# Token facts stored inside the gathered rows, expert output weights loaded during the gated layer, and state space work moved to GpSimd

**Profile.** The page is one execution under the profiler, slowest core; times in us unless marked ns, Lnnn a source line. Parts: engine busy times, 40 slices in busy tenths (PEclk is TensorE's granted clock), DMA queues, the critical chain, the costliest instruction groups (busy, mean ns, idle before and its releaser), DMA issues. The chain is left out here.

```text
span 1292.2 us, 20798 instructions
## 1 busy us (share of the span) xinstructions
PE 975.8 (76%) x7684; PEld 712.6 (55%) x7684; DVE 639.5 (49%) x1202; ACT 447.3 (35%) x791; POOL 255.9 (20%) x310
## 2 busy tenths in 40 slices
PE   1059488829999942999986478888888755999886
PEld 1059466623444432988876144545555435988875
DVE  7976346659999861333322433444434254433231
ACT  0046233439888630222221133333332221322221
POOL 1500000000000001344442212212221102444431
PEclk9579788968999985999999578878888666999998
DMA  1000230000000069011110900000000063101110
GB/s 42 0 1 0 57 152 1 0 5 1 1 0 0 1 247 389 22 33 27 30 30 7 366 27 1 2 0 0 0 0 1 1 260 153 31 30 34 34 21 4
DMA packets 20767, 64.88 MB, mean 50 GB/s; under 512 B 7933, under 2 KB 12287, under 8 KB 15712
## 3 DMA queue, kind: packets, MB, share of 16 engines
q1 hardware_dynamic: 14400, 53.50, 10.7%
q0 software_dynamic: 6016, 10.47, 3.2%
q10 hardware_dynamic: 288, 0.07, 0.0%
HBM read 55.39 MB, written 10.45 MB: 51 GB/s over the span
## 5 line engine op out<-in xcount | busy, mean ns | idle before, releaser
L975 PE MATMUL gatec_s_ps<-gatec_e,gatec_diag 64*64 64x512 f32 x1024 | 119.1, 604 | 22.2 <-DVE gatec_diag L887 22.2
L938 ACT ACTIVATE gatec_e<-gatec_e 128x2048 f32<-128x2048 f32 x64 | 120.1, 1907 | 23.7 <-DVE gatec_e L879 23.1
L1422 ACT ACTIVATE moe1c_hid<-moe1c_h_ps,moe1c_wa 128x128 f32<-128x128 f32 x192 | 54.7, 368 | 166.8 <-PE moe1c_h_ps L1512 166.8
L1422 ACT ACTIVATE moe0c_hid<-moe0c_h_ps,moe0c_wa 128x128 f32<-128x128 f32 x184 | 52.4, 368 | 170.3 <-PE moe0c_h_ps L1512 170.3
L1512 PE MATMUL moe0c_h_ps<-moe0c_xt,moe0c_wa 128*128 128x128 f32 x736 | 91.7, 286 | 14.1 <-DMA moe_w_all<-f_w 13.5
L1512 PEld LDWEIGHTS moe0c_h_ps<-moe0c_xt,moe0c_wa 128*128 128x128 f32 x736 | 91.3, 202 | 15.8 <-issue 14.7
L451 PE MATMUL s4b_prod<-s4b_vd,s4b_cw 128*64 128x64 f32 x1024 | 60.9, 226 | 50.1 <-DVE s4b_cw L416 50.1
L1524 PE MATMUL moe1c_y_ps<-moe_w_all,moe1c_hid 128*128 x384 | 90.0, 389 | 8.4 <-ACT moe1c_hid L1422 4.9
L1751 DVE TENSOR_REDUCE attn_qk<-attn_s_ps 128x4 f32<-128x512 f32 x64 | 58.4, 955 | 74.4 <-PE attn_s_ps L1928 74.1
L1512 PEld LDWEIGHTS moe1c_h_ps<-moe1c_xt,moe1c_wa 128*128 128x128 f32 x768 | 91.8, 196 | 2.9 <-issue 1.8
L1512 PE MATMUL moe1c_h_ps<-moe1c_xt,moe1c_wa 128*128 128x128 f32 x768 | 92.2, 280 | 1.2 <-DVE moe1c_xt L1368 1.2
(11 more groups left out here) (425 smaller groups left out, 1666.5 us busy)
## 6 DMA issues: line engine op xcount, KB each, us to landing
moe_w_all<-f_w SPq DMA_DIRECT2D x17, 1024.0 KB, 26.6
tower_w_all<-f_w SPq DMA_DIRECT2D x9, 1028.0 KB, 16.8
moe_w_all<-f_w SPq DMA_DIRECT2D x8, 1028.0 KB, 14.9
gate_ab<-a_neg SPq DMA_DIRECT2D x1, 4096.0 KB, 12.3
rows<-tower_h SPq DMA_DIRECT2D x2, 2048.0 KB, 7.4
tower_h<-h_mid SPq DMA_DIRECT2D x1, 1536.0 KB, 10.6
moe_b_all<-f_b SPq DMA_DIRECT2D x1, 1152.0 KB, 11.7
s4a_xt<-x SPq DMA_DIRECT2D x1, 1024.0 KB, 5.4
```

The lines of the kernel that those rows point to most:

```text
L938: nc.scalar.activation(part, part, ACT.Exp).then_inc(e_ready, 1)
L975: last = mm(s_ps[par][to, r, cols], lhs[of], rhs[of, cols], start=start, stop=stop)
L1422: nc.scalar.activation(hid[:, par, m], h_ps[par][:, m], gelu, bias=wa[:, par, DC * FF + m:DC * FF + m + 1]).then_inc(hid_ready, 1)
```

**Old kernel.**

| what | value |
|---|---|
| time, median of 3 runs | 1289.04 us (1287.17 to 1289.6) |
| the profiled execution: its time / its span | 1294.7 us / 1292.2 us |
| TensorE busy | 975.8 us (76%) |
| VectorE busy | 639.5 us (49%) |
| ScalarE busy | 447.3 us (35%) |
| GpSimd busy | 255.9 us (20%) |
| mean granted clock of TensorE | 0.864 |

**Computes.**

```python
# state space kernel
dtA = A * dt[:, None]
dA = (1.0 + dtA / 2) / (1.0 - dtA / 2)
C_term = C * B[None]
V = exp(log(dA)[:, :, None] * arange(L))            # powers of dA
h = 2.0 * einsum('chn,hnl->chl', C_term, V).real
# gated layer
h = h + gated(layernorm(h), ...)
# first expert layer: one expert per token, scaled by its route probability
t = layernorm(h)
routes = argmax(t @ switch_w + switch_b)
y = gelu(t @ w1[e] + b1[e]) @ w2[e] + b2[e]         # e = routes of the token
h = h + y * route_prob_max[:, None]
# attention, then the second expert layer with capacity and fallback expert
h = h + attention(layernorm(h), ...)
h = h + moe(layernorm(h), ...)
```

**Patch.** The tile of token rows grows from 256 to 260 elements a row. The last four hold the row's facts, and rows and facts are stored to DRAM with one transfer, issued by ScalarE when the facts are ready, instead of rows at the layer's start and facts later. A block is gathered with one indirect transfer instead of two; four gathers instead of three are issued ahead, and in the loop the gather of block j+4 stands before the scatter of block j, where before the gather of block j+3 came, and then the scatter of block j. In the first expert layer, seven of the eight experts' second weights are loaded during the gated layer, into the memory of its two large tiles, each as two token tiles of it are done with; the first up product no longer waits for the second weights, only the first down product does. In the state space stage GpSimd makes the coefficients (the factor 2 moves into ScalarE's copies), and of the last doubling of the larger table VectorE makes three quarters of the groups and GpSimd one quarter.

```diff
@@ -229,10 +232,14 @@
             t4 = sb("t4", [P, NG, NHI // 2])
             squared = sem("squared")
 
-            def double(eng, e, made, one, total, a, b, re, im_, m, k):
-
-                dr, di = spread(d_re[:, k, :], 2, m), spread(d_im[:, k, :], 2, m)
-                a, b = a[:, :, 0:m], b[:, :, 0:m]
+            coefficients = sem("coefficients")
+            sixteenth = sem("sixteenth")
+            BY_DVE = 3 * NG // 4
+
+            def double(eng, e, made, one, total, a, b, re, im_, m, k, gs=slice(0, NG)):
+
+                dr, di = spread(d_re[:, k, gs], 2, m), spread(d_im[:, k, gs], 2, m)
+                a, b, re, im_ = a[:, gs, 0:m], b[:, gs, 0:m], re[:, gs], im_[:, gs]
                 new_r, new_i = re[:, :, m:2 * m], im_[:, :, m:2 * m]
                 e.tensor_tensor(a, re[:, :, 0:m], dr, ALU.mult).then_inc(made, one())
                 e.tensor_tensor(b, im_[:, :, 0:m], di, ALU.mult).then_inc(made, one())
...
@@ -277,9 +284,23 @@
                     pool.wait_ge(masked, total())
                     nc.gpsimd.memset(w_im[:, :, 0:1], 0.0).then_inc(masked, one())
                     pool.wait_ge(masked, total())
+                    pool.wait_ge(loaded[1], 32)
+                    g = nc.gpsimd
+                    xr, xi = xt[:, :, :, 0], xt[:, :, :, 1]
+                    br, bi = spread(bt[:, :, 0], 1, NB), spread(bt[:, :, 1], 1, NB)
+                    g.tensor_tensor(cr[:], xr, bi, ALU.mult).then_inc(coefficients, 1)
+                    g.tensor_tensor(ci[:], xi, br, ALU.mult).then_inc(coefficients, 1)
+                    g.tensor_tensor(c1[:], xr, br, ALU.mult).then_inc(coefficients, 1)
+                    g.tensor_tensor(c2[:], xi, bi, ALU.mult).then_inc(coefficients, 1)
+                    pool.wait_ge(coefficients, 4)
+                    g.tensor_tensor(ci[:], ci[:], cr[:], ALU.add).then_inc(coefficients, 1)
+                    pool.wait_ge(coefficients, 5)
+                    g.tensor_tensor(cr[:], c1[:], c2[:], ALU.subtract).then_inc(coefficients, 1)
                     pool.wait_ge(squared, 1)
                     for k in range(3):
                         double(pool, nc.gpsimd, masked, one, total, s3, t4, w_re, w_im, 1 << k, 5 + k)
+                    pool.wait_ge(sixteenth, 1)
+                    double(pool, nc.gpsimd, masked, one, total, s1, t2, v_re, v_im, 16, 4, slice(BY_DVE, NG))
 
                 @block.tensor
                 def _(pe):
...
@@ -342,25 +364,13 @@
                     v.scalar_tensor_tensor(da[:, 1, :], tm[:, 1, :], 2.0, tm[:, 5, :], op0=ALU.mult,
                                            op1=ALU.mult).then_inc(da_ready, 1)
 
-                    dve.wait_ge(loaded[1], 32)
-                    xr, xi = xt[:, :, :, 0], xt[:, :, :, 1]
-                    br, bi = spread(bt[:, :, 0], 1, NB), spread(bt[:, :, 1], 1, NB)
-                    v.scalar_tensor_tensor(c1[:], xr, 2.0, br, op0=ALU.mult, op1=ALU.mult).then_inc(made, one())
-                    v.scalar_tensor_tensor(c2[:], xi, 2.0, bi, op0=ALU.mult, op1=ALU.mult).then_inc(made, one())
-                    v.scalar_tensor_tensor(cr[:], xr, 2.0, bi, op0=ALU.mult, op1=ALU.mult).then_inc(made, one())
-                    v.scalar_tensor_tensor(ci[:], xi, 2.0, br, op0=ALU.mult, op1=ALU.mult).then_inc(made, one())
-                    dve.wait_ge(made, total())
-                    v.tensor_tensor(ci[:], ci[:], cr[:], ALU.add).then_inc(made, one())
-                    dve.wait_ge(made, total())
-                    v.tensor_tensor(cr[:], c1[:], c2[:], ALU.subtract).then_inc(c_ready, 1)
-
                     dve.wait_ge(turned, 1)
                     v.tensor_copy(d_re[:, 0, :], t_ps[:, 0, :]).then_inc(made, one())
                     v.tensor_copy(d_im[:, 0, :], t_ps[:, 1, :]).then_inc(c_ready, 1)
                     v.memset(v_re[:, :, 0:1], 1.0).then_inc(made, one())
                     v.memset(v_im[:, :, 0:1], 0.0).then_inc(made, one())
                     dve.wait_ge(made, total())
-                    dve.wait_ge(c_ready, 2)
+                    dve.wait_ge(c_ready, 1)
 
                     def square(k):
                         a, b = s1[:, :, 0], t2[:, :, 0]
...
@@ -375,8 +385,10 @@
                     for k in range(7):
                         square(k)
                     dve.sem_inc(squared, 1)
-                    for k in range(5):
+                    for k in range(4):
                         double(dve, v, made, one, total, s1, t2, v_re, v_im, 1 << k, k)
+                    dve.sem_inc(sixteenth, 1)
+                    double(dve, v, made, one, total, s1, t2, v_re, v_im, 16, 4, slice(0, BY_DVE))
 
         with ExitStack() as ctx3:
             sb, ps, sem = memory(nc, ctx3, "s4b")
...
@@ -531,13 +543,13 @@
     return mean, rstd
 
 
-def gated_layer(nc, h, ident, w_in, conv_w, gamma, beta, gamma_col, beta_col, w_x, a_param, d_param, w_out, a_neg):
+def gated_layer(nc, h, ident, w_in, conv_w, gamma, beta, gamma_col, beta_col, w_x, a_param, d_param, w_out, a_neg,
+                room, next_w2, next_w2_all, next_w2_loaded):
 
     H = P // 2
     with ExitStack() as ctx:
         sb, ps, sem = memory(nc, ctx, "gate")
-        xc = sb("xc", [P, NT, DI])
-        sz = sb("sz", [P, NT, DI])
+        xc, sz = room[:, :, 0], room[:, :, 1]
         ab = sb("ab", [P, NA * DI])
         g_row = sb("g_row", [P, DI])
         b_row = sb("b_row", [P, DI])
...
@@ -861,6 +873,12 @@
 
             with nc.Block() as block:
 
+                @block.sync
+                def _(sp):
+                    for e_no in range(EARLY):
+                        sp.wait_ge(acc_ready, upto(2 * e_no + 1))
+                        sp.dma_start(next_w2_all[:, e_no].rearrange("p m d -> p (m d)"), next_w2[e_no]).then_inc(next_w2_loaded, 16)
+
                 @block.vector
                 def _(dve):
                     v = nc.vector
...
@@ -1040,24 +1058,23 @@
     G = groups
     WA = DC * FF + FC
     Q = 4
-    FW = 4
-    ones, strict_h, ones_h, slot_no, block_no, place, iota_e, rwc = tables
+    h, fact = h_all[:, :, 0:DM], h_all[:, :, DM:DM + FW]
+    strict_h, ones_h, slot_no, block_no, place, iota_e, rwc = tables
     with ExitStack() as ctx:
         sb, ps, sem = memory(nc, ctx, stage)
-        w1_all = sb("w1_all", [P, G, WA]) if early is None else early[0]
-        w2_all = sb("w2_all", [P, G, FC, DM])
+        w1_all = sb("w1_all", [P, G, WA]) if w1_early is None else w1_early[0]
+        w2_all = sb("w2_all", [P, G, FC, DM]) if w2_early is None else w2_early[0]
         b2_all = sb("b2_all", [P, G, DM])
         owner = sb("owner", [P, NBLK], I32)
         from_row = sb("from_row", [P, NBLK], I32)
         to_row = sb("to_row", [P, NBLK], I32)
-        own_facts = sb("own_facts", [P, NBLK, FW])
         with ExitStack() as ctx2:
             sb, ps, sem = memory(nc, ctx2, stage + "a")
             xt_all = sb("xt_all", [P, Q, Q, DC, P])
             lc = sb("lc", [P, Q, P])
+            ones = sb("ones", [P, P])
             six = sb("six", [P, NT, 6])
             s_sum, s_diff, s_var, s_root = (sb(n, [P, NT]) for n in ("sum_", "diff", "var", "root"))
-            fact = sb("fact", [P, NT, FW])
             logits = sb("logits", [P, NT, NE])
             other = sb("other", [P, NT, NE])
             work = sb("work", [P, NT, NE])
...
@@ -1124,49 +1142,44 @@
 
             @block.sync
             def _(sp):
-                for done_with in spent:
-                    sp.sem_clear(done_with)
-                sp.dma_start(rows.rearrange("(p t) d -> p t d", t=NT), h[:]).then_inc(rows_stored, 16)
-                if early is None:
+                if w1_early is None:
                     for e in range(G):
                         sp.dma_start(w1_all[:, e], w1[e]).then_inc(w1_loaded, 16)
                 sp.dma_start(b2_all[:].rearrange("p e d -> p (e d)"),
-                             b2.rearrange("e d -> (e d)").partition_broadcast(P)).then_inc(w2_loaded, 16)
-                for e in range(G):
+                             b2.rearrange("e d -> (e d)").partition_broadcast(P)).then_inc(b2_loaded, 16)
+                for e in range(0 if w2_early is None else w2_early[2], G):
                     sp.dma_start(w2_all[:, e].rearrange("p m d -> p (m d)"), w2[e]).then_inc(w2_loaded, 16)
+                for done_with in spent:
+                    sp.sem_clear(done_with)
 
             @block.gpsimd
             def _(pool):
                 g = nc.gpsimd
+                g.memset(ones[:], 1.0).then_inc(cleared, 1)
                 for buf in scans:
                     g.memset(buf[:], 0.0).then_inc(cleared, 1)
                 for buf in (hot1, hot2_h, hot3_h):
                     g.memset(buf[:, NT], 0.0).then_inc(cleared, 1)
-                g.memset(fact[:], 0.0).then_inc(cleared, 1)
+                g.memset(fact, 0.0).then_inc(cleared, 1)
 
                 pool.wait_ge(rows_stored, 16)
-                pool.wait_ge(facts_stored, 16)
                 pool.wait_ge(from_ready, 1)
```

(86 more changed lines are left out.)

6 lines of the change are left out of this document (3 added, 3 removed).

**After the run.** Run time went down by 4.3%.

| what | before | after |
|---|---|---|
| time, median of 4 runs | 1288.11 us (1284.89 to 1289.6) | 1232.04 us (1227.35 to 1238.89) |
| ratio, 95% interval | | 0.9572 (0.9511 to 0.9633) |
| the profiled execution: its time / its span | 1294.7 / 1292.2 us | 1227.43 / 1225.6 us |

The kernel became 4.3% faster, 56 us by the medians. The profiled executions lie 66.6 us apart. Of the four runs after, the two short ones (1227 us) had a mean granted clock of 0.90 and the two long ones (1237 and 1239 us) one of 0.87, so some 10 us of a difference between two single executions can be that. Each boundary is the first or last start of a group of instructions in the two traces.

The account below looks back on a forecast made before the run. TensorE was to be the bound once the expert blocks run. The terms summed as 1289 - 16.5 - 19 - 2 + 2 + 1 = 1254.5 us, stated as 1256 us because gains overlap a little; range 1244 to 1270 us.

Parts of the forecast that it names:

- The block loops: Expert blocks: one gather, issued sooner, ends VectorE's wait for the second; 19 us gained of TensorE's 25.4 us idle time.
- one block earlier: Expert block loop: the single gather is also issued a block sooner; counted within the 19 us, no size of its own.
- The start of the first expert layer: First expert layer: 13.5 us wait for second weights goes, row store leaving the queue's head gives 3 us; 16.5 us gained.
- The state space stage: State space stage: six coefficient operations, 7.3 us, leave VectorE, but GpSimd's work stretches VectorE's own; 2 us lost.
- The second layer's head: Second expert layer's start: about 2 us earlier, since only one gather has to land.
- The reload ahead of attention: Reload before attention: the token tile's strided rows make it perhaps 1 us longer.
- The way to a slower kernel: Both expert layers: late row stores cost 15 us each, GpSimd contention 10 us, gathers give nothing; about 1312 us, slower 0.03.

**Why the prediction had the direction right and the size wrong.**

The forecast was 1256 us, 1244 to 1270 us, from 1289 us; measured was 1232.04 us. The main cause of the measured gain is the block loops: with the loop put back whole, the blocks of the two expert layers took 48.7 us more (196.7 and 211.0 us against 172.7 and 186.3 us). The step that failed is the size of this term: the prediction took TensorE's idle time, read in parts of the loops, for all that the loops cost.

- **The block loops, predicted 19 us, measured 48.7 us: the term that failed.** The mechanism was right: VectorE's normalisation of a block waited for the second gather, and the next finished row stood behind it. The size was read from TensorE's idle time, 25.4 us in three stretches of 265 us together, of which 19 us were counted and the rest kept back for TensorE's own changes of buffer. That was wrong three times. The three stretches are not all of the blocks, which take 423 us of the profile before; over all of them TensorE was idle for 57 us, 13.5 us of it in its wait for second weights. Nothing had to be kept back: in the stretches after, TensorE has no idle time. And busy time was taken for the floor. In the stretch from 600 to 700 us before, TensorE was 89.4 us busy with 580 products, 154 ns each; after, 90.0 us held 616 products, 146 ns each, at the same granted clock of 1.00. TensorE's timeline shows why. In it a block is an up group (32 products with the expert's first weights), a turning pair (2 products that transpose a later block's rows) and a down group (16 products with the second weights). Before, with its waits in brackets:

```profile
622.95 3.73 PE L1512 MATMUL moe0c_h_ps<-moe0c_xt,moe0c_wa 128*128 128x128 f32 x32
626.89 0.41 PE L1501 MATMUL moe0c_t_ps<-tower_ident,moe0c_xn 128*128 128x128 f32 x2 [0.20 <-DVE moe0c_xn L1362]
627.76 3.71 PE L1524 MATMUL moe0c_y_ps<-moe_w_all,moe0c_hid 128*128 x16 [0.47 <-ACT moe0c_hid L1422]
```

After:

```profile
1105.16 3.73 PE L1527 MATMUL moe1c_h_ps<-moe1c_xt,moe1c_wa 128*128 128x128 f32 x32
1108.73 0.38 PE L1516 MATMUL moe1c_t_ps<-tower_ident,moe1c_xn 128*128 128x128 f32 x2
1108.95 3.62 PE L1541 MATMUL moe1c_y_ps<-moe_w_all,moe1c_hid 128*128 x16
1112.40 3.73 PE L1527 MATMUL moe1c_h_ps<-moe1c_xt,moe1c_wa 128*128 128x128 f32 x32
```

  The up group is 3.73 us long in both, but after, the next group starts 3.57 us after its start, and the turning pair counts 0.41 us before a wait and makes room after 0.22 us without one. The end of a group counts as busy where nothing follows and overlaps with the next group where something does. Before, the next up group started at 631.31 us, 8.36 us after the one shown; that is 1.12 us more than the 7.24 us after, and only 0.67 us of it shows as idle. The Trainium skill, TensorE: Matmul & The Clock Gate, section "Step-by-step: what each phase is for", tells of the same overlap of one product's drain with the next one's fill; the trace agrees, with 3.73 us against 3.57 us, though the profile models the ends of products. The right floor stood in the trace before, in the chain of waits at the end of the span, where nothing held TensorE up:

```profile
1271.43 3.57 PE moe1c_h_ps L1512 x32
1275.00 6.92 PE moe1c_y_ps L1524 x32
```

  3.57 us for 32 up products and 6.92 us for 32 down products, a block having 16, make 7.03 us, and with the turning pair 7.25 us, where the blocks took 7.8 to 9.4 us, but for the last few of each layer.

- **What in the loop did it.** The prediction named three parts: one gather less, its place ahead of the scatter, and a gather "one block earlier". The last is no gain in the steady state: with four row buffers, the gather of block j+4 waits for the finished row of block j in both kernels. The other two turned out to be all but interchangeable. With one gather but the old order the blocks took 1.5 us more than in the changed kernel, with two gathers but the new order 2.2 us more, with neither 48.7 us more. Each alone brings nearly all blocks from 8.15 us and more to TensorE's 7.25 us, and from there on nothing more is to be had; only with one gather in the old order did late blocks of both layers still take 7.5 to 8.5 us. Part of why the old order was nearly harmless with one gather is that the scatter then took 1.01 us to issue and not 1.65 us; why it took longer in the loop with two gathers stays open.

- **The start of the first expert layer, predicted 16.5 us, measured 18.6 us.** The prediction counted 13.5 us for TensorE's wait for second weights and 3 us for the row store. From the layer's first statistics to the bias step of its first block it took 67.8 us before and 49.2 us after. The total was nearly right, and its parts were not. The wait cost more than its own length, because the up products behind it ran at a granted clock of 0.55, 6.67 us for a group that takes 3.73 us:

```profile
517.09 6.67 PE L1512 MATMUL moe0c_h_ps<-moe0c_xt,moe0c_wa 128*128 128x128 f32 x32 [13.50 <-DMA moe_w_all<-f_w]
```

  The head of the layer, up to the first normalised block, hardly moved, 35.2 to 33.6 us: the row store, issued later, took 13 us to land, and the first gather had to wait for it. And not all of the gain is the preloading's. With only the preloading undone the kernel took 10.7 us more (1242.71 us): the first down product waited for 7.8 us, and the down products behind the wait, at a granted clock of 0.52, took 3 us more. That the rest came from the row store's leaving the place ahead of the weights and from the up products' no longer waiting follows from the change, and wasn't run by itself.

- **The state space stage, predicted 2 us slower, measured 10.6 us slower.** That GpSimd would stretch VectorE's operations was right, and the size was off by five. The sum took the two engines to share a rate. The trace looks like turns by whole instructions: a VectorE operation of 128 x 128 elements, 0.29 us before, took 2.84 us, about as long as the GpSimd instruction of 1024 elements beside it (2.78 us), and one of 128 x 2 elements, 0.17 us before, 2.64 us. The chain of short dependent operations met six of these turns. Moving the coefficients back to VectorE alone brought the first product from 88.5 to 80.0 us, although it gave VectorE 7 us of work again. The Trainium skill, GPSIMD Engine Reference, section "Specifications", has GpSimd share its SBUF interfaces with VectorE, with contention for VectorE's instructions with two inputs in SBUF or in a two-port mode; the trace agrees, with 2.84 us for the first kind. The split of the last doubling lost too: it took 15.7 us, and on VectorE alone 13.7 us.

- **The small terms.** The second layer's head was forecast 2 us shorter; up to the first normalised block it became 1.1 us shorter, and up to the bias step of the first block 2.1 us. The reload ahead of attention was forecast 1 us longer; the stretch from the last scatter to the first score fell from 43.0 to 37.5 us. It was 42.7 us with the loop put back whole, 40.6 us with only the second gather and 38.5 us with only the order put back, so it goes with the old loop, but what in it wasn't isolated.

- **The way to a slower kernel**, row stores that hold back the first gathers by 15 us, did not happen with rows and facts in one transfer. It did happen, with about 10 us in each layer, in the two kernels that had a facts store of 16 bytes a row behind the row store: it landed 26 to 30 us after its issue.

The 66.6 us between the two profiled executions are made up so: 18.6 us in the first layer and 2.1 us in the second from the first statistics to the bias step of the first block, 46.0 us in the blocks from there on (undoing the loop gave 48.7 us), 5.5 us at the start of attention, 5.1 us in the stages that the change hardly touches and that move with the granted clock (4.4 us of it from the first product to the first expert layer, where the clock was 0.91 before and 0.93 after), less 10.7 us in the state space stage.

**What to carry to other kernels.**

Look for the closed loop (here finished row, scatter, gather, gather, normalisation, next finished row), add up its path and compare it with the period of the engine that should be the bound, taken from the starts of consecutive groups without a wait, not from the busy time. Once the path is shorter than that period, further shortening is worth nothing, so of two fixes one may do. Don't give GpSimd long instructions while VectorE works through a chain of short ones: here six short ones of 0.17 to 0.29 us took 2.4 to 2.9 us each, as long as the long ones beside them.

**What the runs showed of the hardware that was not expected.**

- VectorE and GpSimd seem to have taken turns by instruction: VectorE operations of 0.17 to 0.29 us lasted 2.36 to 2.87 us while GpSimd ran instructions of 2.3 to 2.8 us. In the last doubling 1536 elements on VectorE and 512 on GpSimd, both at once, took mostly 2.5 to 2.7 us each, where VectorE alone did all 2048 in 2.29 us.
- The issue of an indirect scatter took mostly 1.65 us in the loop with two gathers behind it and 1.01 us with one, for the same scatter; with two gathers ahead of it, it was 1.02 us.
- After the last step of a block, 0.8 us passed to the start of the scatter when it came first, and 0.3 us to the start of the gather when that came first, in the loops before and after.
- TensorE came back from a wait close to its lower clock level of 1.2 GHz: after 13.5 us and after 7.8 us of standing still the next group ran at a granted clock of 0.55 and 0.52 and took 6.67 us, where such a group takes 3.73 or 3.62 us.
